# First attention of a two-layer decoder: values as stationary operand, four heads on column tiles, softmax division after the transpose

## The chip, the cores and the metric

The kernel runs on one core of one Trainium2 chip. The metric is the time of one execution on the device in microseconds (us). The kernel before takes 707.44 us, the median of 3 runs (707.2 to 707.47).

## The reference

A decoder of two layers for x of 4 batches x 256 positions x 256 features, in fp32. Each layer has an attention, a small graph attention over a context, and a mixture of experts, with norms between them. The change lies in the first attention of layer 0:

```python
q, k, v = proj(Wq, bq), proj(Wk, bk), proj(Wv, bv)      # 16 heads of 16 features
scores = jnp.einsum('bhqd,bhkd->bhqk', q, k) / math.sqrt(D)
scores = jnp.where(causal[None, None], -jnp.inf, scores) + alibi_bias[None]
probs = jax.nn.softmax(scores, axis=-1)
out = jnp.einsum('bhqk,bhkd->bhqd', probs, v)
return out.transpose(0, 2, 1, 3).reshape(B, S, E) @ Wo.T + bo
```

Beside it stands the first graph attention, whose threshold is the 76th largest of 256 similarities per row; its adjacency is added to x after the attention. Then come a norm, a shared expert, and a router that sends each position to one of eight experts.

## The kernel before, in words

Five engines run their own programs in order and wait for each other on semaphores. The order of work on each is written by hand, as loops over steps n = 16 b + h, one per head h of batch b, 64 in all. SyncE (SP) issues the DMAs, also in order.

**One head.** GpSimd masks the q of one head out of 128 features (`qm`, four buffers, line 527). TensorE (`scores`) makes two fp32 matmuls with `qm` as stationary operand: 128 queries by 128 keys, and the other 128 queries by 256 keys; the block above the diagonal is left out. They go to one of three PSUM banks. VectorE adds the position bias and takes the maximum (L825, L827), ScalarE makes the exponentials and their sums `psums` (L1177, L1179) into one of six buffers `pr`. TensorE transposes the three 128 x 128 blocks (`turn_probs`, step n serves head n-3), ScalarE copies them to `prT` (L1184, two buffers), and TensorE multiplies (`values`, step n serves head n-5): the transposed probabilities are the stationary operand, the 16 columns of v of that head the moving one, so that queries come out on the partitions.

**What TensorE's order is.** In each step: `scores(n)`, `turn_probs(n-3)`, `values(n-5)`. `turn_probs(n)` waits for the exponentials of head n and for ScalarE's copy of head n-2; `scores(n)` for qm and for VectorE's maximum of head n-3.

**VectorE between heads.** The 76th largest value is found in top-k parts (L708, L711), spread over the steps: 16 in batch 0 (in ten of its steps), 16, 14 and 12 in the others (in fourteen).

**The epilogue** of a batch lies in the steps of the next ones; `EPILOGUE` (line 354) gives VectorE's parts with their offset in steps, counted from the batch's last start plus 16. At 7 it takes the reciprocal of the sums and multiplies it into the values (L767, L769). TensorE transposes the result at step 8 (`heads_transposed`) and the adjacency at 9; ScalarE copies the transposed heads rounded to fp32r (`oT_high`, step 9), VectorE takes the rest (part "low", offset 10, L775), and TensorE projects (`heads_out`, step 10) with three one-pass products per block, high x high, high x low, low x high (`product3`). Then VectorE adds the adjacency, the residual, norms, and at offset 21, in step 5 of the batch after next, makes the third norm (L686), for which GpSimd makes a root (`roots_of`, L519) after its step 7. `low_part` follows at offset 24.

GpSimd's program also holds two additions to x per batch (L534, steps 5 and 7) and, in batch 1, the splitting of the shared expert's weights (L510, L514). Behind step 64 come the tail steps with the last heads, the first part of the shared expert (`shared_up(0)`) among them, and then, in this order on TensorE: heads transposed, adjacency transposed, norm transposed, projection, `shared_up(1)` to `(3)`, router.

**Loads.** Eight experts' first weights `gu` are 1 MB each. The last three lie where the similarities and the buffers of this stage were, and are loaded when the last batch is projected and its adjacency added (lines 399 to 402); behind them on SP's queue follow `sd` and eight `dn` of 512 KB.

Of the kernel before, what the change touches and what calls it, by code (L numbers as in the profile page):

```python
# [22 lines left out]
P = 128  # L23
B, S, E = 4, 256, 256
T = B * S // P
TB = S // P
# [7 lines left out]
NSLOT = T + NEXP - 1  # L34
HALF = B * S // 2
# [26 lines left out]
def decoder(nc, a, sorted_in, sorted_out, out):  # L62
    ctx = ExitStack()
    with ctx:
# [48 lines left out]
        at_gu_tail = cursor[0] - 3 * K * 2 * FI * 4  # L113
# [8 lines left out]
        v = sb("v", [P, T, E])  # L122
        awh = sb("awh", [P, 4, K, E], F32R)
        awl = sb("awl", [P, 4, K, E], F32R)
        alibi = sb("alibi", [P, H0, S])
        at_raw = cursor[0]
        aw = sb("aw", [P, 4, K, E])
        cursor[0] = at_raw
        on = sb("on", [P, TB, E])
        oh = sb("oh", [P, K, S], F32R)  # L130
        ol = sb("ol", [P, K, S], F32R)
        adj = sb("adj", [P, TB, S])
        pr = sb("pr", [P, PR, 3 * P])
        prT = sb("prT", [P, 2, 3 * P])
# [5 lines left out]
        brow = sb("brow", [P, 2, E])  # L140
# [9 lines left out]
        qm = sb("qm", [P, QM, S])  # L150

# [134 lines left out]
        o_out, oT_ready, oh_ready, ol_ready, wo_ready = (sem(n) for n in ("o_out", "oT_ready", "oh_ready", "ol_ready", "wo_ready"))  # L286
# [67 lines left out]
        EPILOGUE = ((7, "heads"), (10, "low"), (11, "adjacency"), (12, "residual"), (13, "statistics"), (15, "norm"),  # L354
# [20 lines left out]
        def _(sp):  # L375
# [5 lines left out]
            for w in range(4):  # L381
                sp.dma_start(aw[:, w, :, :], a["aw"][w].rearrange("(k p) n -> p k n", p=P)).then_inc(aw_in[w], 16)
# [6 lines left out]
            for e in range(NEXP - 3):  # L389
                sp.dma_start(gu[:, e], a["gu"][e].rearrange("(k p) n -> p k n", p=P)).then_inc(gu_in, 16)  # L390
# [10 lines left out]
            for e in range(NEXP - 3, NEXP):  # L401
                sp.dma_start(gu[:, e], a["gu"][e].rearrange("(k p) n -> p k n", p=P)).then_inc(gu_in, 16)
# [63 lines left out]
        def _(pool):  # L466
# [30 lines left out]
            for w in range(4):  # L497
# [22 lines left out]

            for n in range(STEPS + TAIL):
                b, h = divmod(n, H0)
                if n < STEPS:
                    if h == 0:
# [3 lines left out]
                                       headmask[:, h % HB:h % HB + 1].broadcast_to([P, S]), ALU.mult)\  # L528
# [142 lines left out]
        def _(dve):  # L671
# [56 lines left out]
            for b in range(B):  # L728
                if b + 1 < B:
                    low_part(b + 1, b + 1)  # L730
                if b < B - 1:
                    topk_parts(TOPK_DONE[0] * b // (B - 1), TOPK_DONE[0] * (b + 1) // (B - 1))
                dve.wait_ge(v_ready, b + 1)
                dve.tensor_tensor(v[:, TB * b:TB * b + TB, :], ps[2][:].rearrange("p (t e) -> p t e", t=TB),
                                  brow[:, 0:1, :].broadcast_to([P, TB, E]), ALU.add).then_inc(v_out, 1)
# [26 lines left out]
            def epilogue(b, part, link):  # L762

                xb = x[:, ds(b * TB, TB), :]
                if part == "heads":
                    dve.wait_ge(p_ready, b * H0 + H0)
                    link(dve.reciprocal(prec[:], psums[:, b % 2]))  # L767
                    dve.wait_ge(pv_ready, b * H0 + H0)
                    dve.tensor_tensor(on[:].rearrange("p t (h d) -> p (t h) d", h=H0),  # L769
                                      ps[4 + b % 2][:].rearrange("p (a d) -> p a d", d=D0),  # L770
                                      flat(prec[:]).unsqueeze(2).broadcast_to([P, TB * H0, D0]),
                                      ALU.mult).then_inc(o_out, 1)
                elif part == "low":
                    dve.wait_ge(oh_ready, b + 1)
                    dve.tensor_tensor(flat(ol[:]), ps[7][:], flat(oh[:]).bitcast(F32), ALU.subtract).then_inc(ol_ready, 1)  # L775
# [34 lines left out]
            for n in range(STEPS + TAIL):  # L810
# [11 lines left out]
                if b == 0:  # L822
                    dve.wait_ge(alibi_ready, h + 1)
                bank = ps[SCORE_BANKS[n % 3]]
                dve.tensor_tensor_reduce(pr[:, n % PR, 0:P], bank[:, 0:P], alibi[:, h, P:2 * P], 1.0, 3.0e38,  # L825
                                         ALU.add, ALU.min, nmax[:, n % PR, 0:1])
                dve.tensor_tensor_reduce(pr[:, n % PR, P:3 * P], bank[:, P:3 * P], alibi[:, h, :], 1.0, 3.0e38,  # L827
# [14 lines left out]
            epilogue(B - 1, "low", link)  # L842
# [267 lines left out]
        def _(act):  # L1110
# [43 lines left out]
            weight_high(3)  # L1154
            distances(8, H0)

            def oT_high(b):
                act.wait_ge(oT_ready, b + 1)
                act.activation(flat(oh[:]), ps[7][:], ACT.Copy).then_inc(oh_ready, 1)
# [6 lines left out]
            for n in range(STEPS + TAIL):  # L1166
                b, h = divmod(n, H0)
                if batch_at(n, 9) is not None:
                    oT_high(batch_at(n, 9))
# [3 lines left out]
                if n < STEPS:  # L1173
                    if h == 0:
                        wait_past(act, o_out, b - 1)
                    act.wait_ge(max_ready, n + 1)
                    act.activation(pr[:, n % PR, 0:P], pr[:, n % PR, 0:P], ACT.Exp, scale=-1.0,  # L1177
                                   bias=nmax[:, n % PR, 0:1], accum_out=psums[:, b % 2, 0, h:h + 1])
                    act.activation(pr[:, n % PR, P:3 * P], pr[:, n % PR, P:3 * P], ACT.Exp, scale=-1.0,  # L1179
                                   bias=nmax[:, n % PR, 1:2], accum_out=psums[:, b % 2, 1, h:h + 1]).then_inc(p_ready, 1)  # L1180
                if 3 <= n < STEPS + 3:
                    act.wait_ge(pT_ready, n - 2)
                    wait_past(act, pv_ready, n - 4)
                    act.activation(prT[:, (n - 3) % 2, :], ps[2 + (n - 3) % 2][:, 0:3 * P], ACT.Copy).then_inc(pT_out, 1)  # L1184
# [4 lines left out]
            oT_high(B - 1)  # L1189
# [165 lines left out]
        def _(pe):  # L1355
# [58 lines left out]
            def heads_transposed(b):  # L1414
                pe.wait_ge(o_out, b + 1)
# [5 lines left out]
                last.then_inc(oT_ready, 1)  # L1421
# [466 lines left out]
```

## Time and profile before

| | |
|---|---|
| median of 3 runs | 707.44 us |
| profiled execution | 703.94 us, span 702.0 us |
| TensorE (PE) busy | 664.7 us, 95% |
| VectorE (DVE) busy | 329.2 us, 47% |
| ScalarE (ACT), GpSimd (POOL) busy | 282.4 us, 243.7 us |
| first attention's steps | 37 to 160 us |
| chain that ended last | PE 77%, DVE 12% |
| dn loads | 512 KB each, 9.6 us from issue to landing |

The span runs from the first to the last instruction of the program; the execution's own time is 1.94 us more. PE is the matmul side of TensorE, PEld its weight loads. A row of the windows view gives a stretch and its length, then each engine's busy time with its number of instructions. In a timeline row an idle time in brackets is that of the engine just before, with what ended it. Equal instructions in a row are merged, with their count; an fp32 matmul shows as two records. A record's length holds its latency, so records of one engine overlap, and what one costs is the distance to the next one's start. The granted clock is a share of 2.4 GHz; 0.5 would be 1.2 GHz throughout.

### The profile page before, as it was taken

The page shows a single profiled execution, that of the slowest core. Times are in us where ns is not written, and L with a number is a line of the kernel's source. Part 1 is how long each engine was busy: PE and PEld are TensorE (multiplying, and loading weights), DVE is VectorE, ACT ScalarE, POOL GpSimd, SP SyncE. Part 2 cuts the span into 40 slices and gives each one's busy share as a digit, 9 for nine tenths or more (in the row PEclk, how much of TensorE's full clock was granted, in tenths as well). Part 3 has the DMA queues.
Part 4 walks back from the last instruction along what each step waited for, and adds up shares of the span by engine and source line. Part 5 has one row for each costly group of instructions (what it writes and reads, how often), then busy time and mean ns, then how long its engine had stood idle before and what let it go on. Part 6 is the DMA issues. An engine that isn't in the chain of part 4 may idle for free.

```text
span 702.0 us, 11094 instructions
## 1 busy us (share of the span) xinstructions
PE 664.7 (95%) x3950; PEld 565.4 (81%) x3950; DVE 329.2 (47%) x956; ACT 282.4 (40%) x612; POOL 243.7 (35%) x240
## 2 busy tenths in 40 slices
PE   8989999998789999987999999999999999988997
PEld 6978979897555666676898889888888888888997
DVE  5989999985411111172111121212121212289898
ACT  6588677852412222154333333333333333620431
POOL 5067543510220000166457353443444412333311
PEclk9999999998999999999999999999999999999999
DMA  8450000003921111024101010101100004000001
GB/s 266 187 173 2 2 1 2 2 1 139 362 100 30 46 45 46 31 61 161 57 23 39 22 37 23 58 23 37 37 22 0 0 1 135 30 1 1 1 16 46
DMA packets 25050, 39.81 MB, mean 57 GB/s; under 512 B 3184, under 2 KB 17712, under 8 KB 24880
## 3 DMA queue, kind: packets, MB, share of 16 engines
q1 hardware_dynamic: 24240, 37.17, 16.0%
q0 software_dynamic: 768, 2.10, 0.9%
q8 instruction: 25, 0.41, 0.2%
q14 instruction: 17, 0.14, 0.1%
HBM read 33.23 MB, written 6.03 MB: 56 GB/s over the span
## 4 chain that ended last, share of the span: by engine, by line
PE 77%; DVE 12%; ACT 3%; POOL 3%; issue 3%; DMA 1%; DVEq 0%; POOLq 0%; ACTq 0%
PE banks L1358 12%; PE banks L1360 12%; PE banks L1359 12%; PE banks L1569 7%; PE banks L1674 4%; PE banks L1663 4%; PE banks L1585 4%; PE banks L1453 2%; PE banks L1446 2%; PE banks L1732 2%; PE banks L1675 2%; PE banks L1664 2%; PE banks L1445 2%; DVE xn L686 2%; PE banks L1466 1%
## 5 line engine op out<-in xcount | busy, mean ns | idle before, releaser
L950 DVE TENSOR_TENSOR masked<-banks,decay 128x768 f32<-128x768 f32 x32 | 30.6, 957 | 152.7 <-PE banks L1664 152.7
L604 POOL TENSOR_TENSOR square_sum<-square_sum,squares 128x512 f32<-128x512 f32 x32 | 41.1, 1285 | 130.1 <-ACT squares L1276 130.1
L1358 PE MATMUL banks<-xh,wh 128*128 128x512 f32 x192 | 78.1, 407 | 1.4 <-DVE xl L696 1.4
L1360 PE MATMUL banks<-xh,wl 128*128 128x512 f32 x192 | 75.1, 391 | 0.0
L1359 PE MATMUL banks<-xl,wh 128*128 128x512 f32 x192 | 75.0, 390 | 0.0
L527 POOL TENSOR_TENSOR qm<-qT,headmask 128x256 f32<-128x256 f32 x64 | 39.7, 624 | 51.0 <-PE banks L1446 50.9
L1569 PE MATMUL banks<-gu,xgT 128*128 x120 | 54.2, 594 | 1.8 <-ACT xgT L1210 1.8
L957 DVE SCALAR_TENSOR_TENSOR heads<-gd,banks 128x512 f32 (+1 forms) x32 | 22.0, 688 | 63.6 <-PE banks L1675 63.6
L1276 ACT ACTIVATE squares<-banks 128x512 f32<-128x512 f32 x32 | 19.1, 598 | 64.5 <-DVE heads L957 64.5
L1358 PEld LDWEIGHTS banks<-xh,wh 128*128 128x128 f32 x192 | 36.2, 188 | 7.9 <-DVE xl L696 1.7
L1360 PEld LDWEIGHTS banks<-xh,wl 128*128 128x128 f32 x192 | 36.0, 188 | 8.1
L1569 PEld LDWEIGHTS banks<-gu,xgT 128*128 128x128 f32 x120 | 22.6, 190 | 24.6 <-issue 24.0
L1359 PEld LDWEIGHTS banks<-xl,wh 128*128 128x128 f32 x192 | 36.2, 189 | 6.4
L1358 PE MATMUL banks<-vh,xh 128*128 128x256 f32 x128 | 37.7, 294 | 1.1 <-ACT vd L1270 1.1
L1446 PE MATMUL banks<-kT,qm 128*128 128x256 f32 x128 | 38.2, 380 | 0.0
L1674 PE MATMUL banks<-masked,vd 128*128 128x256 f32 x128 | 38.2, 380 | 0.0
L1663 PE MATMUL banks<-qd,kd 128*128 128x256 f32 x128 | 38.1, 379 | 0.0
L1177 ACT ACTIVATE pr<-pr,nmax 128x128 f32<-128x128 f32 x64 | 25.5, 399 | 29.2 <-DVE nmax L827 29.1
L899 DVE TENSOR_TENSOR rh<-banks,rgate 128x512 f32<-128x512 f32 x15 | 10.4, 691 | 57.2 <-PE banks L1578 36.8
L1359 PE MATMUL banks<-vl,xh 128*128 128x256 f32 x128 | 36.2, 283 | 0.0
L1360 PE MATMUL banks<-vh,xl 128*128 128x256 f32 x128 | 36.2, 282 | 0.0
L1453 PE MATMUL banks<-ident,pr 128*128 128x128 f32 x192 | 32.0, 276 | 3.8 <-ACT prT L1184 3.4
(276 smaller groups left out, 1834.1 us busy)
## 6 DMA issues: line engine op xcount, KB each, us to landing
gu<-in_gu SPq DMA_DIRECT2D x8, 1024.0 KB, 9.7
head_raw<-in_heads SPq DMA_DIRECT2D x16, 384.0 KB, 3.0
dn<-in_dn SPq DMA_DIRECT2D x8, 512.0 KB, 9.6
v_raw<-in_vpairs SPq DMA_DIRECT2D x8, 256.0 KB, 2.6
wo<-in_wo SPq DMA_DIRECT2D x1, 2048.0 KB, 7.7
sorted_in<-zero_row SPq DMA_DIRECT2D x15, 128.0 KB, 3.5
xg<-sorted_in SPq DMA_DIRECT2D x15, 128.0 KB, 2.2
sorted_out<-yb SPq DMA_DIRECT2D x15, 128.0 KB, 1.7
```

Of the source, the lines that this page charges most:

```text
L527: pool.tensor_tensor(qm[:, n % QM, :], qT[:, h // HB, ds(b * S, S)], headmask[:, h % HB:h % HB + 1].broadcast_to([P, S]), ALU.mult)\
L604: pool.tensor_tensor(square_sum[:, half], square_sum[:, half], squares[:, half], ALU.add)\
L950: dve.tensor_tensor(masked[:, p], banks[:, 4:6, 0:S + P], decay[:, ds(h, 1), :].broadcast_to([P, TB, S + P]), ALU.mult).then_inc(masked_re ...
L1358: pe.matmul(dst, lh, rh, start=first, stop=False)
L1359: pe.matmul(dst, lh, rl, start=False, stop=False)
L1360: return pe.matmul(dst, ll, rh, start=False, stop=last)
L1446: pe.matmul(bank[:, P:3 * P], qm[:, n % QM, P:2 * P], kT[:, h // HB, ds(b * S, S)], start=True, stop=True).then_inc(s_ready, 1)
L1453: last = pe.transpose(ps[2 + n % 2][:, i * P:(i + 1) * P], pr[:, n % PR, i * P:(i + 1) * P], ident[:])
L1569: last = pe.matmul(ps[1 + 4 * (j % 2) + bank][:], xgT[:, j % 2, k, :], gu[:, ds(e, 1), k, bank * FI:(bank + 1) * FI], start=(k == 0), stop ...
L1585: last = pe.matmul(ps[4][:, 0:E], rhT[:, j % 2, m, :], dn[:, ds(e, 1), m, :], start=(m == 0), stop=(m == FB - 1))
L1663: pe.matmul(ps[4 + j][:, 0:S], kd[:, i, c0:c0 + P], qd[:, i, c0:c0 + S], start=True, stop=True)
L1674: pe.matmul(ps[6 + p][:, j * S:(j + 1) * S], vd[:, t, i * D1:(i + 1) * D1], masked[:, p, j, 0:S], start=True, stop=False)
```

## The change

**Values.** v becomes two arrays, `v_even` and `v_odd`, with the columns of every second head set to zero. For a group of four heads that are all even or all odd (`TURN` orders the heads 0, 2, 4, 6, 1, 3, 5, 7), 32 columns of v, one head's 16 and 16 zeros, are the stationary operand and the transposed probabilities, 256 and then 128 columns, the moving one. Each head's output goes to 32 partitions of its own, so the four heads stand side by side on the array's column tiles. Features come out on the partitions, as the projection needs them; the odd group is added to the even one in PSUM. `values` runs once per four heads, at the step of the fourth; `prT` has eight buffers.

**Division.** VectorE's reciprocal moves to step 3. GpSimd spreads it over each head's 16 features (`spread_sums`, before qm of step 4), TensorE transposes that to bank 7 (`sums_spread`, step 8), VectorE copies it and multiplies it into the values (offset 9).

**Projection.** ScalarE's copy and VectorE's "low" part go; `heads_out` makes four fp32 matmuls with the unsplit weight, before the adjacency's transposes; after the last step it also stands before the norm's. The split of that weight goes from ScalarE and GpSimd.

**Room.** v_odd and the larger `prT` lie in the place of a fourth expert's weights, so four (`LATE`) instead of three are loaded after the stage. GpSimd sets the zeros before its first root; VectorE writes v in two halves.

```diff
-        EPILOGUE = ((7, "heads"), (10, "low"), (11, "adjacency"), (12, "residual"), (13, "statistics"), (15, "norm"),
+        EPILOGUE = ((3, "sums"), (9, "heads"), (11, "adjacency"), (12, "residual"), (13, "statistics"), (15, "norm"),
...
+            for half, dst in ((1, v_even), (0, v_odd)):
+                pool.memset(dst[:].rearrange("p t (i s d) -> p (t i) s d", s=2, d=D0)[:, :, half, :], 0.0).then_inc(consts, 1)
...
+            def spread_sums(b):
+                pool.wait_ge(sums_ready, 2 * b + 1)
+                pool.tensor_tensor(on[:].rearrange("p t (h d) -> p (t h) d", d=D0),
+                                   flat(prec[:]).unsqueeze(2).broadcast_to([P, TB * H0, D0]),
+                                   ones[:, 0:1].unsqueeze(2).broadcast_to([P, TB * H0, D0]), ALU.mult).then_inc(sums_ready, 1)
+
             for n in range(STEPS + TAIL):
                 b, h = divmod(n, H0)
+                if batch_at(n, 4) is not None:
+                    spread_sums(batch_at(n, 4))
...
-                if part == "heads":
+                if part == "sums":
                     dve.wait_ge(p_ready, b * H0 + H0)
-                    link(dve.reciprocal(prec[:], psums[:, b % 2]))
-                    dve.wait_ge(pv_ready, b * H0 + H0)
-                    dve.tensor_tensor(on[:].rearrange("p t (h d) -> p (t h) d", h=H0),
-                                      ps[4 + b % 2][:].rearrange("p (a d) -> p a d", d=D0),
-                                      flat(prec[:]).unsqueeze(2).broadcast_to([P, TB * H0, D0]),
-                                      ALU.mult).then_inc(o_out, 1)
-                elif part == "low":
-                    dve.wait_ge(oh_ready, b + 1)
-                    dve.tensor_tensor(flat(ol[:]), ps[7][:], flat(oh[:]).bitcast(F32), ALU.subtract).then_inc(ol_ready, 1)
+                    dve.reciprocal(prec[:], psums[:, b % 2]).then_inc(sums_ready, 1)
+                elif part == "heads":
+                    dve.wait_ge(sums_turned, b + 1)
+                    dve.wait_ge(pv_ready, (b + 1) * H0 // NG)
+                    dve.tensor_copy(flat(oT[:]), ps[7][:]).then_inc(o_out, 1)
+                    dve.wait_ge(o_out, 2 * b + 1)
+                    dve.tensor_tensor(flat(oT[:]), ps[4 + b % 2][:], flat(oT[:]), ALU.mult).then_inc(o_out, 1)
...
             def heads_out(b):
-                pe.wait_ge(ol_ready, b + 1)
+                pe.wait_ge(aw_in[3], 16)
+                pe.wait_ge(o_out, 2 * b + 2)
                 for t in range(TB):
                     for k in range(K):
-                        tc = slice(t * P, (t + 1) * P)
-                        last = product3(ps[7][:, t * E:(t + 1) * E], oh[:, k, tc], ol[:, k, tc],
-                                        awh[:, 3, k, :], awl[:, 3, k, :], k == 0, k == K - 1)
+                        last = pe.matmul(ps[7][:, t * E:(t + 1) * E], oT[:, k, t * P:(t + 1) * P], awo[:, k, :],
+                                         start=(k == 0), stop=(k == K - 1))
...
+            def values(g):
+                b, k, odd = g // 4, g // 2 % 2, g % 2
+                pe.wait_ge(pT_out, NG * (g + 1))
+                if g % 4 == 0:
+                    wait_past(pe, o_out, 2 * b - 2)
+                    wait_past(pe, adj_summed, b - 1)
+                vb, bank = (v_even, v_odd)[odd], ps[4 + b % 2]
+                for q0, t, part in ((0, 0, slice(0, 2 * P)), (P, 1, slice(2 * P, 3 * P))):
+                    for u in range(NG):
+                        c0 = k * P + u * 2 * D0
+                        last = pe.matmul(bank[u * 2 * D0:(u + 1) * 2 * D0, k * S + q0:(k + 1) * S],
+                                         vb[:, b * TB + t, c0:c0 + 2 * D0], prT[:, (NG * g + u) % (2 * NG), part],
+                                         start=(t == 0 and not odd), stop=(t == 1 and odd == 1))
+                last.then_inc(pv_ready, 1)
...
-                if 5 <= n < STEPS + 5:
-                    values(n - 5)
+                if 5 <= n < STEPS + 5 and (n - 5) % NG == NG - 1:
+                    values((n - 5) // NG)
...
-                for offset, stage in ((8, heads_transposed), (9, adjacency_transposed), (10, heads_out)):
+                for offset, stage in ((8, sums_spread), (10, heads_out), (10, adjacency_transposed)):
```

## Rows read from the trace of the kernel before

**Rows 1.** Windows, first attention; PE, PEld, DVE, ACT, POOL busy; PEclk, DMA share, GB/s.

```profile
38.16:61.97 23.81, 22.63 (x170) 20.04 (x169) 22.41 (x114) 19.50 (x76) 13.86 (x22) 1.00 0.36 125
61.97:92.86 30.89, 30.67 (x241) 28.05 (x239) 27.94 (x130) 23.30 (x86) 19.27 (x26) 1.00 0.01 2
92.86:124.50 31.64, 30.20 (x234) 27.28 (x234) 30.02 (x129) 22.84 (x83) 12.89 (x20) 1.00 0.01 2
124.50:152.51 28.01, 27.11 (x216) 24.89 (x214) 25.97 (x119) 21.06 (x78) 9.89 (x15) 1.00 0.01 1
160.29:167.87 7.58, 5.67 (x25) 5.28 (x26) 3.92 (x7) 2.09 (x4) 0.00 (x0) 0.55 0.00 0
```

**Rows 2.** Waits of VectorE, 36 to 160 us: who for whom, us, times, longest.

```profile
DVE pr L825 <- PE banks L1446: 6.1, 13, 1.1
DVE ol L775 <- ACT oh L1159: 0.7, 2, 0.5
```

**Rows 3.** Timeline of TensorE, one head: start, us, engine, line, operation, shapes, count.

```profile
62.68 0.47 PE L1445 MATMUL banks<-kT,qm 128*128 128x128 f32 x2
62.98 0.60 PE L1446 MATMUL banks<-kT,qm 128*128 128x256 f32 x2
63.42 0.49 PE L1453 MATMUL banks<-ident,pr 128*128 128x128 f32 x3
63.75 0.29 PE L1462 MATMUL banks<-v,prT 128*128 128x16 f32 x2
64.33 0.47 PE L1445 MATMUL banks<-kT,qm 128*128 128x128 f32 x2
```

**Rows 4.** Timeline, heads 14 and 17 on VectorE, transposes between; idle in brackets.

```profile
59.57 0.27 DVE L825 CUSTOM_DVE_ANT_0 pr<-banks,alibi 128x128 f32<-128x128 f32 x1
...
61.74 0.52 PE L1453 MATMUL banks<-ident,pr 128*128 128x128 f32 x3 [0.28 <-ACT prT L1184]
...
63.62 0.29 DVE L825 CUSTOM_DVE_ANT_0 pr<-banks,alibi 128x128 f32<-128x128 f32 x1 [0.23 <-PE banks L1446]
```

**Rows 5.** Timeline of VectorE in batch 2, steps 3 to 7.

```profile
98.80 0.27 DVE L825 CUSTOM_DVE_ANT_0 pr<-banks,alibi 128x128 f32<-128x128 f32 x1
...
100.13 0.28 DVE L825 CUSTOM_DVE_ANT_0 pr<-banks,alibi 128x128 f32<-128x128 f32 x1
...
101.35 1.09 DVE L686 TENSOR_SCALAR xn<-x,mv,rstd 128x256 f32<-128x256 f32 x2
...
104.92 0.33 DVE L767 RECIPROCAL prec<-psums 128x32 f32<-128x32 f32 x1
```

**Rows 6.** Timeline of GpSimd in batches 1 and 2.

```profile
62.48 1.27 POOL L514 TENSOR_TENSOR sgl<-shared_raw,sgh 128x512 fp32r<-128x512 f32 x1
...
67.69 0.73 POOL L534 TENSOR_TENSOR x<-x,brow 128x256 f32<-128x256 f32 x1
68.63 0.61 POOL L527 TENSOR_TENSOR qm<-qT,headmask 128x256 f32<-128x256 f32 x1 [0.21 <-PE banks L1446]
69.20 1.04 POOL L510 TENSOR_TENSOR suh<-shared_raw,ones 128x512 fp32r<-128x512 f32 x1
...
98.28 0.71 POOL L519 TENSOR_TENSOR rstd<-ve,mhalf 128x2 f32<-128x2 f32 x1
```

**Rows 7.** Timeline of the tail: VectorE, TensorE, SyncE's queue.

```profile
160.29 0.69 DVE L769 TENSOR_TENSOR on<-banks,prec 128x512 f32<-128x512 f32 x1 [3.55 <-PE banks L1466]
...
164.93 0.56 PE L1358 MATMUL banks<-awh,oh 128*128 128x256 f32 x1
...
167.64 0.45 PE L1358 MATMUL banks<-xh,sgh 128*128 128x512 f32 x1
167.87 1.41 SPq L402 DMA_DIRECT2D gu<-in_gu  x3
...
169.91 15.63 SPq L405 DMA_DIRECT2D dn<-in_dn  x8
...
202.94 0.44 PE L1558 MATMUL banks<-ident,xg 128*128 128x128 f32 x2 [1.41 <-DVE hT L801]
```

More of the change, by code:

```diff
@@ L34 @@
 NSLOT = T + NEXP - 1
+LATE = 4
+NG = 4
+TURN = (0, 2, 4, 6, 1, 3, 5, 7)
 HALF = B * S // 2
@@ L150, in decoder @@
         qm = sb("qm", [P, QM, S])
+        prT = sb("prT", [P, 2 * NG, 3 * P])
+        v_odd = sb("v_odd", [P, T, E])
+        assert cursor[0] <= at_gu_tail + LATE * K * 2 * FI * 4
         cursor[0] = at_xh
@@ L285, in decoder @@
         pT_ready, pT_out, pv_ready = sem("pT_ready"), sem("pT_out"), sem("pv_ready")
-        o_out, oT_ready, oh_ready, ol_ready, wo_ready = (sem(n) for n in ("o_out", "oT_ready", "oh_ready", "ol_ready", "wo_ready"))
+        o_out, sums_turned, sums_ready, wo_ready = (sem(n) for n in ("o_out", "sums_turned", "sums_ready", "wo_ready"))
         epi_step, topk_step, tanh_ready, adj_ready, adjT_ready, adj_summed, mask_step = (
@@ L388, in _ @@
             sp.dma_start(nw[:], a["nw"]).then_inc(nw_in, 16)
-            for e in range(NEXP - 3):
+            for e in range(NEXP - LATE):
                 sp.dma_start(gu[:, e], a["gu"][e].rearrange("(k p) n -> p k n", p=P)).then_inc(gu_in, 16)
@@ L400, in _ @@
             sp.wait_ge(adj_summed, B)
-            for e in range(NEXP - 3, NEXP):
+            for e in range(NEXP - LATE, NEXP):
                 sp.dma_start(gu[:, e], a["gu"][e].rearrange("(k p) n -> p k n", p=P)).then_inc(gu_in, 16)
@@ L496, in _ @@
             root(3, 1)
-            for w in range(4):
+            for w in range(3):
                 pool.wait_ge(awh_ready, w + 1)
@@ L733, in _ @@
                 dve.wait_ge(v_ready, b + 1)
-                dve.tensor_tensor(v[:, TB * b:TB * b + TB, :], ps[2][:].rearrange("p (t e) -> p t e", t=TB),
-                                  brow[:, 0:1, :].broadcast_to([P, TB, E]), ALU.add).then_inc(v_out, 1)
+                for s_, dst in ((0, v_even), (1, v_odd)):
+                    halves = [ap.rearrange("p t (i s d) -> p t i s d", s=2, d=D0)[:, :, :, s_, :] for ap in
+                              (dst[:, TB * b:TB * b + TB, :], ps[2][:].rearrange("p (t e) -> p t e", t=TB),
+                               brow[:, 0:1, :].broadcast_to([P, TB, E]))]
+                    last = dve.tensor_tensor(halves[0], halves[1], halves[2], ALU.add)
+                last.then_inc(v_out, 1)
             dve.wait_ge(slopes_in, 16)
@@ L841, in _ @@
             epilogue(B - 2, "third norm", link)
-            epilogue(B - 1, "low", link)
             shared_hidden(0)
@@ L1412, in _, with sums_spread @@
                 project(b)
-            def heads_transposed(b):
-                pe.wait_ge(o_out, b + 1)
+            def sums_spread(b):
+                pe.wait_ge(sums_ready, 2 * b + 2)
                 pe.wait_ge(xl_ready, min(B + b, 2 * B - 2))
@@ L1420, in heads_transposed @@
                                             on[:, t, k * P:(k + 1) * P], ident[:])
-                last.then_inc(oT_ready, 1)
+                last.then_inc(sums_turned, 1)
             def adjacency_transposed(b):
@@ L1454, in turn_probs @@
                 last.then_inc(pT_ready, 1)
-            def values(n):
-                b, h = divmod(n, H0)
-                pe.wait_ge(pT_out, n + 1)
-                if h == 0:
-                    wait_past(pe, o_out, b - 1)
-                c0, bank = h * D0, ps[4 + b % 2]
-                pe.matmul(bank[:, c0:c0 + D0], prT[:, n % 2, 0:P], v[:, ds(b * TB, 1), c0:c0 + D0],
-                          start=True, stop=True)
-                pe.matmul(bank[:, E + c0:E + c0 + D0], prT[:, n % 2, P:2 * P], v[:, ds(b * TB, 1), c0:c0 + D0],
-                          start=True, stop=False)
-                pe.matmul(bank[:, E + c0:E + c0 + D0], prT[:, n % 2, 2 * P:3 * P], v[:, ds(b * TB + 1, 1), c0:c0 + D0],
-                          start=False, stop=True).then_inc(pv_ready, 1)
+            def values(g):
[12 more added lines that the diff above has]
+                last.then_inc(pv_ready, 1)
             pe.wait_ge(q_out, B)
@@ L1472, in _ @@
             pe.wait_ge(sim_out, B)
+            pe.wait_ge(consts, 3)
             def shared_down(half):
```

53 lines of the change are left out of this document (25 added, 28 removed).

## Prediction

> **What bounds the kernel now.** I read the page first: TensorE is busy 95% of the span, so everything seems to hang on it. The windows, cut where VectorE starts a batch of the first attention [rows 1], show another picture there: TensorE and VectorE are both nearly full. VectorE's idle time is 23.81 - 22.41 = 1.40 us in batch 0, 2.95 in batch 1, 1.62 in batch 2, 2.04 in batch 3: 8.0 us in all. That is the most the stage can lose while VectorE's work stays, whatever is saved on TensorE. The view of waits names what stands behind it: 6.1 us, 13 times, for score matmuls, 0.7 for ScalarE's copy of the heads [rows 2]; the rest, 0.3 a batch, are short gaps, which I take to stay. The timelines then show why VectorE waits.
>
> TensorE's step for one head [rows 3]: scores from 62.68 to 63.42 (0.74), three transposes to 63.75 (0.33), three value matmuls with 16 moving columns to 64.33 (0.58); 1.65 us. VectorE starts its head 0.94 us after TensorE starts its scores (62.68 to 63.62, rows 3, 4).
>
> A loop through three engines matters more [rows 4]. TensorE works in order, and at step n the transposes of head n-3 wait until ScalarE has copied head n-5, which it does behind the exponentials of head n-2. VectorE starts head 14 at 59.57; the transposes begin at 61.74, released by that copy, 2.17 us later; then come the values, the next scores at 62.68, head 17 at 63.62. So what stands between transposes and next scores comes on top: head n+1 starts no earlier than head n-2 plus 3.46 us plus the value work (4.05 here, with 0.59 of values). VectorE's own three steps there are 4.05 less 0.23 idle, 3.82.
>
> **Value matmuls.** Removed: 3 per head, 0.58 us, 2.3 for four heads. Added once per four heads: eight fp32 matmuls, each of two records as now. A record with 256 moving columns takes 0.22 us (two from 62.98 to 63.42, rows 3), one with 128 columns 0.11 (three transposes in 0.33). One after the other: 4 x 2 x (0.22 + 0.11) = 2.64. All four tiles side by side: 0.66. No matmul of the trace uses column tiles, so these are the bounds. The two records of one matmul use the same columns and must follow each other; only the second record of one head can lie beside the first of the next. That chain has 5 slots of 0.22 and 4 of 0.11, 1.54 us. Entering and leaving it may cost up to 0.16 each (a 128-column matmul lasts 0.27 us, 0.49 for three less two starts of 0.11, and yields one every 0.11). I take V = 1.8, next to the chain; bounds 0.66 and 2.64 + 0.3 = 2.9.
>
> Here the Trainium skill speaks against the change: "TensorEngine Tiling (Array Packing)", section "Key Properties", says that changing the tiling mode, not just the tile, drains the engine. No row here shows such a change; by the rule the full 0.3 us is paid per group, V = 1.85, and the sum below grows by 0.2.
>
> TensorE's work for four heads falls from 6.6 to 4 x 1.07 + 1.8 = 6.1 us, but the values now stand in one lump, in every fourth step, between transposes and scores. By the loop that step needs 3.46 + 1.8 = 5.26 us for three VectorE steps. Where VectorE has 3.82 (batch 1, first group) it idles 1.44 instead of 0.23. In batch 0, twelve steps share 22.41 - 4 x 0.6 us, three of them 5.0 on average and more in the ten that hold all its sixteen top-k parts: next to nothing.
>
> **Softmax sums.** VectorE's reciprocal (0.33 us, rows 5) moves from step 7 to step 3 of the next batch, and GpSimd spreads it before it makes qm for step 4. GpSimd's operations of this size take 1.04 (times ones, the same form) to 1.27 us [rows 6]; I take 1.1. GpSimd works in order: behind the spread stand qm of steps 4 to 7, two additions to x, and the root that VectorE's third norm in step 5 needs. In batch 2 VectorE would start the reciprocal at 98.80 [rows 5]. Then 0.33, 0.07 for the semaphore, spread 1.1, qm 0.57 (68.63 to 69.20, rows 6), 0.05: scores start at 100.92, VectorE's head 0.9 later at 101.8. VectorE's own work is done at 98.80 + 0.35 + 1.33 = 100.48 (its step: 98.80 to 100.13). **Idle 1.4 us, in each of batches 1 to 3** (1.3 with 1.04, 1.5 with 1.27). That GpSimd runs up to four heads ahead of TensorE does not help: qm of step 4 itself stands behind the spread.
>
> In batches 2 and 3 the root is late next: spread done at 100.3, four qm 2.3, two additions 1.45, root 0.71: 104.8. VectorE has finished step 4 at 101.8 + 1.33 = 103.1 and waits 1.7 for its third norm (now it starts that at 101.35, rows 5, and finds the root made from 98.28 on, rows 6). Batch 1 has no third norm, but the value group of step 4 lies behind the late scores: 100.92 + 0.74 + 0.35 + V + 0.94, in batch 2's times 104.75, against 103.1: 1.65 idle.
>
> **Rest of the epilogue.** VectorE gets a copy and a product in place of a product (0.69 us, rows 7) and a low part of the same size: equal, within 0.1. The group of step 8 and the spread transposes (0.44) behind it set the product: 2.17 + 0.35 + 1.8 + 0.44 + 0.07 = 4.8 us after a head's start, against three VectorE steps of 1.4: 0.6 idle in batch 1, and 0.1 where the low part of the third norm (0.7) stands among them. Output projection: twelve one-pass matmuls of 256 columns (12 x 0.11 = 1.3) become four of two records, 8 x 0.22 = 1.75; VectorE meanwhile has its copy, its product and two heads to do. The waits behind the old projection and its copy go; they are part of the 8.0. ScalarE loses a copy per batch and, like GpSimd, one weight split; both run beside the others. v written as two halves costs VectorE one more start, some 0.1 in each of four projections: +0.3, while qm of the first head comes earlier. The memsets run before GpSimd's first root, in its idle time; uncovered they would cost 1 us at most.
>
> **Sum for the stage,** in VectorE's idle time. Batch 0: 1.40 to 0.6 (its first fill stays), -0.8. Batch 1: 2.95 to 0.3 + 1.44 + 1.4 + 1.65 + 0.6 = 5.4, +2.45. Batch 2: 1.62 to 0.3 + 1.4 + 1.7 + 0.1 = 3.5, +1.9. Batch 3: the same against 2.04, +1.5. Start: +0.3. Total **+5.4**.
>
> **Tail.** Now VectorE is let go by the last values at 160.29; the projection (164.93 to 167.64) ends a stretch with a granted clock of 0.55, mostly at 1.2 GHz [rows 1, 7]. New: two lumps, 3.6 us against 5 x 0.58 for the last five heads, so 0.7 later, 160.95; then transposes 0.44, copy and product 1.5, projection 1.75, two sets of transposes 0.9. The shared projection, now at 167.64, starts at 165.5 with 2.4 GHz, and at 168.6 with 1.2 (matmuls twice as long). VectorE's residual stands behind a low part that TensorE's last transposes release, 1.4 us later: it gains 0.5 or loses 2. The routing needs both. The middles are -1.3 and +1.4; I take -0.4, 2.4 GHz being a little likelier, since TensorE then waits less often there.
>
> **DMA.** A fourth expert's megabyte moves behind the stage, on SP's queue ahead of sd and dn. From 167.87 to the last dn issue at 185.54 plus its 9.6 us to landing (page) are 27.3 us for 7.5 MB, 3.6 per MB: the end moves from 195.1 to 198.8, and TensorE needs the weights at 202.94, where it waits for VectorE's hT [rows 7]. Hidden, with 4 us to spare; uncovered, up to 3.6.
>
> Sum: 5.4 - 0.4 = **+5.0**. The profiled execution takes 703.94 (span 702.0 and 1.94 around it), so 708.9; the median of the runs is 3.5 above it, so 712.4; I say 712.
>
> **Rivals.**
> (1) *The column tiles don't run side by side* (the change doesn't do what it says): V = 2.9. Batch 1: 0.3 + 2.5 + 1.4 + 2.75 + 1.7 = 8.65, +5.7; batches 2 and 3 +3.1 and +2.7 (step 8 then costs 1.2); batch 0 -0.3, start +0.3, tail +1.8 (two longer lumps): +13, 720.5. For it: no row shows two matmuls streaming at once; records overlap by their latency alone.
> (2) *All four tiles overlap:* V = 1.0 with its ends. Batch 1: 0.3 + 0.64 + 1.4 + 0.85 = 3.2, +0.25; batches 2 and 3 +1.8 and +1.4, as the root sets them; batch 0 -0.8, start +0.3, tail -2.0: +1.0, 708.4. Against it: two records on the same columns. The Trainium skill, "TensorE: Matmul & The Clock Gate", section "Part 3: Packing small matmuls", gives a pack the span of one matmul plus about 4 ns per further tile; no run here shows it, and this rival is what it would make of the change.
> (3) *Faster: the spread is hidden.* Place: step 4 of batches 1 to 3. It decides from the point where the reciprocal is ready 1.4 us (batch 1) or 3.1 us (2 and 3) before VectorE runs out of scores and roots. For it: VectorE waits little in batches 2 and 3 now, so TensorE and GpSimd run ahead there. Against: the lead ends at qm of step 4. Then batch 1: 0.3 + 1.44 + 1.3 + 0.6 = 3.6, +0.65; batches 2 and 3 0.7 each, -0.9 and -1.3; batch 0 -0.8, start +0.3, tail -0.4: -2.5, 705.
>
> **Numbers.** Forecast 47%, own range 709 to 715 (V from 1.54 to 2.1, either clock in the tail); rival 1 15%, rival 2 16%, rival 3 22%. A measurement of this kernel tells 0.2%, 1.4 us, from no change: faster is below 706.0, slower above 708.9. Faster: most of rival 3, a quarter of rival 2, a little of the forecast: 0.25. Same: 0.17. Slower: 0.58. The range from 703.5 to 718.5 leaves out rival 1 and the case in which rivals 2 and 3 meet.
>
> **What would show it.** VectorE idle in front of step 4's reduction in batches 1 to 3, behind scores that waited for qm; the third norm waiting for GpSimd's root; idle at steps 17 and 21; value records that lie beside each other in pairs. Wrong if VectorE's idle time over the four batches falls below 8 us, or if GpSimd's spread ends before TensorE has run out of qm.

## The result, and the profile after

The changed kernel takes 710.04 us (median of 8 runs) against 707.32 for the kernel before (8 runs): a ratio of 1.005, with a 95% interval from 1.003 to 1.007, so 2 to 5 us slower. The profiled execution takes 709.4 us, its span is 707.5, 5.5 more than before. The two medians are only 2.7 us apart. The profiled execution of the kernel before, 703.94 us, is shorter than each of its 54 runs on record (704.12 at the least), so a comparison of the two profiles overstates the loss; in which of their rows is not shown.

TensorE is 15 us less busy than before (664.7), and the kernel is slower. First the page: busy times, and the granted clock in 40 slices of 17.7 us, in tenths.

```profile
PE 649.8 (92%) x3806; PEld 532.8 (75%) x3806; DVE 328.7 (46%) x960; ACT 279.7 (40%) x607; POOL 246.9 (35%) x245
...
PEclk9999989999999999999999999999999999999999
```

The windows, cut like [rows 1] where VectorE starts a batch (columns as there); the last one is the tail, from VectorE's part of the last heads to about its residual.

```profile
39.10:61.77 22.67, 18.48 (x135) 12.91 (x135) 22.05 (x113) 19.11 (x75) 12.94 (x20) 1.00 0.38 128
61.77:93.66 31.89, 27.07 (x214) 19.81 (x215) 27.39 (x129) 22.78 (x86) 19.36 (x26) 0.95 0.00 1
93.66:126.87 33.21, 26.89 (x199) 19.93 (x198) 29.32 (x129) 22.43 (x83) 13.35 (x21) 0.90 0.01 1
126.87:156.74 29.87, 23.83 (x173) 17.39 (x171) 25.98 (x119) 20.84 (x78) 11.01 (x17) 0.94 0.00 1
164.14:171.94 7.80, 6.24 (x25) 5.22 (x26) 3.83 (x8) 0.97 (x2) 0.00 (x0) 0.78 0.00 0
```

Against [rows 1], batch 0 is 1.1 us shorter, batches 1 to 3 are 1.0, 1.6 and 1.9 longer: +3.3 for the stage. TensorE now idles in all of them, and the granted clock, 1.00 before, is 0.90 to 0.95 in batches 1 to 3. VectorE's idle time is 0.62, 4.50, 3.89 and 3.89: 12.9 us against 8.0. (Its busy time is 1.6 us less than before; what that comes from was not traced.) The waits of VectorE, as in [rows 2], say where the idle time lies:

```profile
DVE pr L846 <- PE banks L1462: 9.0, 7, 2.1
DVE xn L704 <- POOL rstd L528: 2.0, 2, 1.3
DVE xl L714 <- ACT xh L1133: 0.7, 1, 0.7
```

Thirteen short waits for scores have become seven, four of them over 1.5 us, and two new ones stand behind GpSimd's root. The border in batch 2, from the timeline (engine, line, operation, shapes, idle time before it and its releaser), answers [rows 5]:

```profile
99.42 0.33 DVE L789 RECIPROCAL prec<-psums 128x32 f32<-128x32 f32 x1
...
103.19 0.29 DVE L846 CUSTOM_DVE_ANT_0 pr<-banks,alibi 128x128 f32<-128x128 f32 x1 [2.14 <-PE banks L1462]
...
105.24 1.02 DVE L704 TENSOR_SCALAR xn<-x,mv,rstd 128x256 f32<-128x256 f32 x2 [0.75 <-POOL rstd L528]
...
99.84 1.04 POOL L533 TENSOR_TENSOR on<-prec,ones 128x512 f32<-128x512 f32 x1 [9.96 <-DVE prec L789]
100.83 1.19 POOL L545 TENSOR_TENSOR qm<-qT,headmask 128x256 f32<-128x256 f32 x2
...
101.50 0.79 PE L1461 MATMUL banks<-kT,qm 128*128 128x128 f32 x2 [3.14 <-POOL qm L545]
102.09 1.06 PE L1462 MATMUL banks<-kT,qm 128*128 128x256 f32 x2
```

GpSimd has been idle for 9.96 us when the reciprocal comes; qm of step 4, which it could have made in that time, is made after the spread. TensorE idles 3.14 us for it, and the scores then take twice as long as in [rows 3] (0.59 between the two starts instead of 0.30): 1.2 instead of 2.4 GHz. VectorE starts 1.69 us after the scores, not 0.94, and then idles another 0.75 us for the root.

The groups of values on TensorE, one at full clock and one behind the border. The first three rows are the same group, cut 0.04, 0.28 and 1.3 us after its start:

```profile
54.71 0.42 PE L1483 MATMUL banks<-prT,v_odd 128*32 128x256 f32 x4
...
54.71 0.64 PE L1483 MATMUL banks<-prT,v_odd 128*32 128x256 f32 x8
...
54.71 0.86 PE L1483 MATMUL banks<-prT,v_odd 128*32 128x256 f32 x16
55.49 0.49 PE L1461 MATMUL banks<-kT,qm 128*128 128x128 f32 x2
...
103.72 1.51 PE L1483 MATMUL banks<-prT,v_odd 128*32 128x256 f32 x16
```

Four records start within 20 ns, eight by 0.26 us; the next scores start 0.78 us after the group. The four tiles run side by side.

The tail and the loads, to be held against [rows 7]; the last row is of the view of DMA issues, with the size and the us from issue to landing:

```profile
164.14 0.69 DVE L793 COPY oT<-banks 128x512 f32<-128x512 f32 x1 [3.17 <-PE banks L1435]
...
165.70 3.49 PE L1452 MATMUL banks<-awo,oT 128*128 128x256 f32 x8 [1.60 <-DVE oT L795]
...
170.73 0.69 DVE L714 TENSOR_TENSOR xl<-banks,xh 128x512 fp32r<-128x512 f32 x1 [3.93 <-ACT xh L1133]
...
171.94 0.68 DVE L803 TENSOR_TENSOR x<-banks,x 128x512 f32<-128x512 f32 x1
...
188.41 8.81 PE L1502 MATMUL banks<-sd,hT 128*128 128x256 f32 x32
...
174.29 0.51 SPq L409 DMA_DIRECT2D sd<-in_sd  x1
...
sd<-in_sd SPq DMA_DIRECT2D x1, 512.0 KB, 13.4
```

The projection takes 3.5 us, at 1.2 GHz. Everything from the routing to 203 us is 3.9 later than before, 0.3 more come at 325 us, and the last 1.25 us of the span's 5.5 at 647 us, in the second layer, which the change does not touch. TensorE waits 2.60 us there for VectorE in both profiles; the windows of 2 us behind that wait, the first of the kernel before, the second of the changed one:

```profile
644.00:646.00 2.00, 2.00 (x19) 2.00 (x18) 1.83 (x9) 0.00 (x0) 0.00 (x0) 1.00 0.00 0
```

```profile
648.30:650.30 2.00, 2.00 (x12) 2.00 (x12) 1.83 (x9) 0.00 (x0) 0.00 (x0) 0.56 0.00 0
```

The same wait, once with the clock at 2.4 GHz behind it and once at 1.2 (12 matmuls instead of 19). No step of the change reaches so far.

### The profile page after: what moved, and what is told of

Its sections match the earlier page's. It is cut to its first block, busy times and chain, and to the rows that moved or that the text cites. A ratio compares the mean times of both kernels' runs of the same rounds, so it can differ in the third digit from the quotient of the medians.

```text
span 707.5 us, 10810 instructions
## 1 busy us (share of the span) xinstructions
PE 649.8 (92%) x3806; PEld 532.8 (75%) x3806; DVE 328.7 (46%) x960; ACT 279.7 (40%) x607; POOL 246.9 (35%) x245
## 4 chain that ended last, share of the span: by engine, by line
PE 67%; DVE 17%; issue 7%; POOL 4%; ACT 3%; DMA 1%; SPq 0%; POOLq 0%; DVEq 0%; ACTq 0%
PE banks L1373 11%; PE banks L1375 10%; PE banks L1374 10%; PE banks L1589 7%; PE banks L1694 4%; PE banks L1683 4%; PE banks L1605 4%; PE banks L1752 2%; PE banks L1695 2%; PE banks L1684 2%; DVE xn L704 2%; DVE work L729 2%; DVE stats L695 2%; DVE top L726 2%; PE banks L1462 2%
## 5 line engine op out<-in xcount | busy, mean ns | idle before, releaser
L1469 PE MATMUL banks<-ident,pr 128*128 128x128 f32 x192 | 33.5, 286 | 13.4 <-ACT prT L1200 12.9
L1469 PEld LDWEIGHTS banks<-ident,pr 128*128 128x128 f32 x192 | 23.5, 146 | 28.3 <-ACT pr L1193 22.8
L1462 PE MATMUL banks<-kT,qm 128*128 128x256 f32 x128 | 40.0, 395 | 0.0
```

Of the source, the lines that this page charges most:

```text
L1462: pe.matmul(bank[:, P:3 * P], qm[:, n % QM, P:2 * P], kT[:, h // HB, ds(b * S, S)], start=True, stop=True).then_inc(s_ready, 1)
L1469: last = pe.transpose(ps[2 + n % 2][:, i * P:(i + 1) * P], pr[:, n % PR, i * P:(i + 1) * P], ident[:])
```

## The experiments

My theory: the column tiles are a gain, and the loss is the border, where the spread holds up GpSimd's qm and, behind the wait, the clock is at 1.2 GHz. Rivals: the change of the array's tiling itself; the start and the tail; the fourth megabyte. All times are medians; ratios are to the kernel before on the same chip (707.02 us for the first four, 706.46 for the others). Lines are counted in each kernel by itself, so they differ by a few.

**Spread later.**

```diff
-                if batch_at(n, 4) is not None:
-                    spread_sums(batch_at(n, 4))
+                at = batch_at(n, 4) if n >= STEPS else batch_at(n, 8)
+                if at is not None:
+                    spread_sums(at)
```

> The changed kernel with one move: GpSimd spreads the reciprocals of a batch before qm of step 8 instead of step 4 (the last batch as it was); the reciprocal itself stays in step 3. Theory border (the loss is the spread that holds up qm, and the half clock of TensorE after it): VectorE's idle time at the borders of batches 1 to 3 (1.54 + 2.02, 2.14 + 0.75 + 0.58, 2.14-like: 1.59 + 1.28 + 0.70 us, 10.6 in all) goes, some 2 to 3 us of it come back as short waits for the group of values in the steps after; 709.4 falls to about 702 (700 to 705), which is faster than the kernel before. Theory column tiles (the loss is the change of the array's tiling itself): nothing moves, 709 to 710. Theory ends (the loss is in the start and the tail): under 1 us moves.

Measured: 704.37 us (12 runs), ratio 0.9975 (0.9953 to 0.9998). Waits of VectorE from 38 to 155 us, and GpSimd in batch 2:

```profile
DVE pr L847 <- PE banks L1463: 2.2, 5, 0.6
DVE xl L715 <- ACT xh L1134: 0.7, 1, 0.7
...
95.59 0.71 POOL L528 TENSOR_TENSOR rstd<-ve,mhalf 128x2 f32<-128x2 f32 x1
97.05 1.04 POOL L533 TENSOR_TENSOR on<-prec,ones 128x512 f32<-128x512 f32 x1 [0.75 <-DVE prec L790]
98.05 0.61 POOL L546 TENSOR_TENSOR qm<-qT,headmask 128x256 f32<-128x256 f32 x1
```

The same operations, in another order: the root and qm of four more steps are made before the reciprocal comes. The waits for scores fall from 9.0 to 2.2 us, those for the root are gone, and the changed kernel is now slightly faster than the one before. So the spread's place at the border was more than the whole loss.

**One tile after the other.**

```diff
-                for q0, t, part in ((0, 0, slice(0, 2 * P)), (P, 1, slice(2 * P, 3 * P))):
-                    for u in range(NG):
+                for u in range(NG):
+                    for q0, t, part in ((0, 0, slice(0, 2 * P)), (P, 1, slice(2 * P, 3 * P))):
```

> The changed kernel with the eight value matmuls of a group in another order: both matmuls of one head, then those of the next, instead of one matmul of each of the four heads and then the other. If matmuls start in program order and one tile's matmuls follow each other (the chain that the prediction counted with), only the last record of a head (0.11 us) lies beside the next head's first: a group takes about 4 x 0.66 - 3 x 0.11 = 2.3 us instead of 0.8, and with V = 2.3 the prediction's own sum gives some 4 to 6 us more than the changed kernel: 713 to 716. If the four tiles take their matmuls each for itself, whatever the order they come in, a group stays at 0.8 us and the time at 709 to 710.

Measured: 710.52 us, ratio 1.0067 (1.0042 to 1.0092), overlapping the changed kernel's 1.003 to 1.007. A group of it, cut 0.05 us after its start and whole, and VectorE's waits at steps 20 and 21, to be held against a later experiment:

```profile
53.97 0.44 PE L1483 MATMUL banks<-prT,v_odd 128*32 128x256 f32 x4
...
53.97 0.88 PE L1483 MATMUL banks<-prT,v_odd 128*32 128x256 f32 x16
54.78 0.49 PE L1461 MATMUL banks<-kT,qm 128*128 128x128 f32 x2
...
69.53 0.29 DVE L846 CUSTOM_DVE_ANT_0 pr<-banks,alibi 128x128 f32<-128x128 f32 x1 [2.27 <-PE banks L1462]
...
72.22 0.29 DVE L846 CUSTOM_DVE_ANT_0 pr<-banks,alibi 128x128 f32<-128x128 f32 x1 [1.38 <-PE banks L1462]
```

Still four records within 0.04 us, and 0.81 us for the group. The first matmul of the second head is issued behind the 128-column matmul of the first head and starts 0.44 us ahead of it. The tiles take their matmuls each for itself; the chain of the prediction does not exist in either order.

**Order of the tail.** The root of batch 2 goes ahead of the last spread; the transposes use banks 0 and 2, and `shared_up(2)` waits for the adjacency's sum.

```diff
             sums_spread(B - 1)
-            heads_out(B - 1)
             adjacency_transposed(B - 1)
-            pe.wait_ge(sh_ready, 1)
             transpose_norm(2 * B - 2, B - 2)
+            heads_out(B - 1)
...
-            epilogue(B - 1, "heads", link)
             epilogue(B - 2, "third norm", link)
+            epilogue(B - 1, "heads", link)
             shared_hidden(0)
+            epilogue(B - 1, "adjacency", link)
             low_part(2 * B - 2, B - 2)
-            for part in ("adjacency", "residual", "statistics", "norm", "add norm"):
+            for part in ("residual", "statistics", "norm", "add norm"):
```

> The changed kernel with another order behind the last step: GpSimd's root for batch 2 ahead of its last spread, VectorE's third norm of batch 2 in its wait for the spread sums, and TensorE's transposes of the adjacency and of that norm (in banks 2 and 0) ahead of the projection instead of behind it. Theory tail: the low part of that norm no longer stands between the projection and the residual, so the residual starts at about 169.3 instead of 171.9 and the second shared projection at 169.2 or before instead of 169.8; 1 to 2.5 us of this reach the end: 707 to 708.5. Rival: the routing is bound by TensorE's shared projections, which start 0.6 us earlier: under 0.7 us.

Measured: 707.56 us (12 runs), ratio 1.001 (0.9986 to 1.0033), 2.5 us less than the changed kernel. TensorE's projection and first expert, VectorE's residual:

```profile
165.74 1.97 PE L1457 MATMUL banks<-awo,oT 128*128 128x256 f32 x8 [0.73 <-DVE oT L799]
...
167.82 0.69 DVE L807 TENSOR_TENSOR x<-banks,x 128x512 f32<-128x512 f32 x1 [0.43 <-PE banks L1457]
...
203.76 5.39 PE L1594 MATMUL banks<-gu,xgT 128*128 x8 [0.57 <-ACT xgT L1230]
```

With work in its wait (0.73 us idle instead of 1.60) TensorE makes the projection at 2.4 GHz, 1.97 instead of 3.49 us, and the residual comes 4.1 us earlier, more than the 2.6 expected; the last head comes at 156.78, as in the changed kernel (156.74). In this profile 1.7 of it go again at the first expert, whose eight records take 5.39 us, at 1.2 GHz, where the changed kernel's take 3.70.

**Work in the wait at the border.**

```diff
+                if n < STEPS and n > H0 and n % H0 == 4:
+                    for _ in range(6):
+                        pe.matmul(ps[7][:, 0:S], kT[:, 0, 0:P], kT[:, 0, 0:S], start=True, stop=True)
                 if n < STEPS:
                     scores(n)
```

> The changed kernel with six fp32 matmuls of 256 columns (kT by kT, into bank 7, which is free there; 6 x 0.44 us at full clock) on TensorE ahead of the scores of step 4 in batches 1 to 3, in the place of its wait for qm. It prices the clock apart from the wait. If the half clock behind the wait costs as much as the wait (values of the group at 1.07 instead of 0.78 us, transposes and scores twice as long, so that VectorE is idle again in step 5), the granted clock stays at 1.0 there, VectorE's second idle time at the border goes (2.0 us in batch 1, 0.6 in batch 2), and the time falls by 2 to 4 us, to 706 to 708. If the wait for qm alone counts, it stays at 709 to 710.5, since the six matmuls add up to 0.7 us where the wait is 1.95.

Measured: 707.9 us (10 runs), ratio 1.0024 (0.9999 to 1.0049). VectorE at the border of batch 2, and TensorE there:

```profile
100.94 0.29 DVE L846 CUSTOM_DVE_ANT_0 pr<-banks,alibi 128x128 f32<-128x128 f32 x1 [1.41 <-PE banks L1462]
...
103.71 1.32 DVE L704 TENSOR_SCALAR xn<-x,mv,rstd 128x256 f32<-128x256 f32 x2 [1.47 <-POOL rstd L528]
...
99.97 0.49 PE L1461 MATMUL banks<-kT,qm 128*128 128x128 f32 x2 [0.55 <-POOL qm L545]
...
101.16 0.86 PE L1483 MATMUL banks<-prT,v_odd 128*32 128x256 f32 x16
```

The granted clock is 1.00 in all four batches. At full clock the wait ahead of step 4 is the 1.41 us of the prediction, to be read beside the 2.14 above, and the root comes 1.47 late; in batch 1 the first wait rises from 1.54 to 1.92 (the six matmuls are longer than TensorE's wait there) and the second falls from 2.02 to 0.66. VectorE's waits for scores and root fall from 11.0 to 9.5 us, the median by 2, though its interval overlaps the changed kernel's 1.003 to 1.007. So by the trace the half clock is about 1.5 us of the border's cost, and the order on GpSimd the rest.

**Both moves.** The diffs of the first and the third experiment together.

> Both moves together on the changed kernel: the spread before qm of step 8 (e1_spread_later) and the other order behind the last step (e3_tail_order). They lie in different stretches, so if each is what it was taken for, the gains add: 710.0 - 5.6 - 2.5 = 702 (700.5 to 703.5), 0.7% below the kernel before. If the tail's gain was paid back by what follows (the routing and the loads behind it), it stays at e1's 704.4.

Measured: 697.82 us (6 runs), ratio 0.9888 (0.9869 to 0.9906): the fastest kernel here, 1.1% below the one before.

```profile
62.26:91.08 28.82, 25.61 (x215) 18.69 (x213) 27.67 (x129) 22.51 (x85) 19.47 (x26) 1.00 0.01 2
91.08:120.69 29.61, 24.49 (x197) 18.04 (x197) 29.22 (x130) 22.49 (x83) 14.08 (x21) 1.00 0.01 2
120.69:147.43 26.74, 21.93 (x171) 16.23 (x169) 25.73 (x119) 20.81 (x77) 11.04 (x16) 1.00 0.00 1
```

These windows are batches 1 to 3: 2.1, 2.0 and 1.3 us shorter than in [rows 1], with VectorE idle 1.15, 0.39 and 1.01. The residual follows VectorE's last head by 11.1 us instead of 15.2. The gain is 4 us more than the sum I expected. Part of that may be the tail, whose 4.1 in the traces were taken for 2.5; but 1.3 of them go again in this profile between the residual and the first expert (37.2 us, against 35.9 with the later spread alone). An execution with the old tail can lose more there than the profile of the later spread shows: with the spread before step 6 (below) the residual follows the last head by 16.9 us. What the rest is, is open; the mean granted clock is also higher here (0.9888 over the runs, 0.9864 with the later spread alone). The tail's order is no part of the change and could be given to the kernel before, which was not run.

**The values twice.**

```diff
-                for q0, t, part in ((0, 0, slice(0, 2 * P)), (P, 1, slice(2 * P, 3 * P))):
+                for r, q0, t, part in [(r, *o) for r in range(2) for o in
+                                       ((0, 0, slice(0, 2 * P)), (P, 1, slice(2 * P, 3 * P)))]:
...
-                                         start=(t == 0 and not odd), stop=(t == 1 and odd == 1))
+                                         start=(t == 0 and not odd and r == 0), stop=(t == 1 and odd == 1 and r == 1))
```

> The changed kernel with every value matmul issued twice (the second pass adds to the first, so the attention's values come out doubled). A group then takes about 0.66 + 0.8 = 1.45 us instead of 0.8, nearer to the 1.8 that the prediction took. It tests the loop that the prediction put V into: if V beyond what VectorE's steps hide becomes its idle time, step 17 waits 1.35 instead of 0.7 us and step 21 2.7 instead of 2.0, batches 2 and 3 change by under 0.5 (GpSimd's root sets them), and the time rises by 1.4 to 2.5 us over the changed kernel: 711.5 to 712.5. If the group lies beside VectorE's work wherever it stands, nothing moves: 709.5 to 710.5.

Measured: 713.94 us (4 runs), ratio 1.0094 (1.0073 to 1.0114). TensorE around a group, and VectorE's waits, at steps 20 and 21 of batch 1 and in all:

```profile
53.93 1.51 PE L1484 MATMUL banks<-prT,v_odd 128*32 128x256 f32 x32
55.36 0.49 PE L1461 MATMUL banks<-kT,qm 128*128 128x128 f32 x2
...
70.11 0.29 DVE L846 CUSTOM_DVE_ANT_0 pr<-banks,alibi 128x128 f32<-128x128 f32 x1 [2.27 <-PE banks L1462]
...
73.43 0.29 DVE L846 CUSTOM_DVE_ANT_0 pr<-banks,alibi 128x128 f32<-128x128 f32 x1 [2.01 <-PE banks L1462]
...
DVE pr L846 <- PE banks L1462: 10.4, 8, 2.3
```

V is 1.43, and the time rises by 0.4%, 3 us, a little more than expected. Step 17 waits 1.33 us, as the loop says (1.35). Step 21 seems not to follow: its wait stays at the changed kernel's 2.0. But step 20 waits 2.27 here and 1.54 there, where its scores still ran at 2.4 GHz; in the experiments tile by tile and on the tail's order, where the values are made once, step 20 waits 2.27 and 2.26, and step 21 then 1.38 and 1.41. Against these the second pass costs 0.6 us at step 21, as it does at step 17. The loop's price holds at both.

**Spread before step 6.** As the first experiment, with 6 for 8.

> The changed kernel with the spread before qm of step 6, between the changed kernel (step 4) and e1_spread_later (step 8). It tells the two things apart that stand behind the spread on GpSimd. qm: the score matmuls of step 6 wait for the reduction of step 3 anyway, about 1.5 us after the reciprocal, and qm comes 2.1 us after it: 0.6 us late for TensorE, which is two heads ahead of VectorE, so nothing for VectorE. The root of the third norm: it stands behind step 7, so about 1.1 + 2 x 0.57 + 1.45 + 0.7 + 0.4 = 4.8 us after the reciprocal, where VectorE wants it after 3.3 to 4: 0.8 to 1.5 us idle in batches 2 and 3. If both hold: 705.5 to 707.5. If qm alone counts: 704 to 705. If the place hardly matters: 709 to 710.

Measured: 705.1 us (10 runs), ratio 0.9967 (0.9947 to 0.9988).

```profile
DVE xn L705 <- POOL rstd L528: 2.3, 2, 1.1
DVE pr L847 <- PE banks L1463: 1.4, 3, 0.6
```

The trace does what was expected: no wait for qm, 1.15 us for the root in each of batches 2 and 3. The time misses the 705.5 and cannot be told from the 704.37 of step 8. Between the profiles (707.82 us here, 700.88 with step 8) the last head comes 2.2 us later than with step 8, and the rest of the difference lies behind it; at the same mean clock, 0.990, the runs differ as well (medians of 704.3 and 701.1 us), but more of these runs had a high clock, for which I have no reason.

**Five megabytes late.** LATE = 5.

> The changed kernel with five experts' first weights loaded behind the stage instead of four (one constant, LATE). One more megabyte takes about 2.0 to 3.6 us on the queue ahead of sd and dn. If the loads are hidden as the prediction counted (the last dn landed some 4 us ahead of the first expert), the time stays at 709.5 to 710.5 and TensorE's wait ahead of the first expert (3.9 us before, VectorE's hT and ScalarE's copy as its releasers) keeps its length. If the fourth megabyte was on the path already, the fifth adds 2 to 3.6 us: 712 to 714.

Measured: 712.8 us (4 runs), ratio 1.0096 (1.0081 to 1.0112), 0.46% or 3.3 us above the changed kernel.

```profile
189.83 9.68 PE L1502 MATMUL banks<-sd,hT 128*128 128x256 f32 x32 [1.62 <-DMA sd<-in_sd]
```

Neither expectation names the place. Not the expert waits but the shared expert's second half, which needs `sd` from the same queue, 20 us before the first expert (210.14). The changed kernel starts it at 188.41 without a wait; its sd is issued at 174.29 and takes 13.4 to landing: 187.7. The fourth megabyte is hidden, with 0.7 us to spare. The profile shows 2.3 of the 3.3 us: these matmuls start 1.43 us later than in the changed kernel and take 9.68 us instead of 8.81, and the first expert comes at 210.14 instead of 207.86.

## Why the prediction came out

The time lay within its range and the sign was right. That does not hold for the steps: two errors cancelled, and part of the agreement is luck. The sum was +5.0 us, and the medians differ by 2.7. The forecast was added to one profile and then raised by 3.5 us, the distance of the kernel before from its own profile; the changed kernel's median lies 0.6 above its profile. The measured 710.0 is nearer to rival 2's 708.4 than to the 712.

**V failed.** I took 1.8 us from the chain of pairs: "only the second record of one head can lie beside the first of the next". It is 0.78. Rival 2 was right that all four tiles overlap, with its 1.0, and I gave it 16%. The rule of the Trainium skill that stands there ("TensorE: Matmul & The Clock Gate", "Part 3: Packing small matmuls", the span of one matmul plus about 4 ns per further tile) agrees with the trace but for the size of the step, 6.6 ns here. I should have weighed it higher than my own reading of two records on the same columns: other tiles have other columns. My own lower bound, four tiles side by side at 0.66 and some 0.1 at the ends, was the value.

**Mode change, overestimated.** I took up to 0.16 us at either end from rows, 0.3 when both are paid. The Trainium skill ("TensorEngine Tiling (Array Packing)", "Key Properties") says that a change of the tiling mode drains the engine. The trace agrees that a change costs something: the group starts 0.2 us after the last full-array transpose does, and the next scores 0.2 after the group's last record does, where the full-array transposes follow each other at 0.11: some 0.1 us at each end.

**Border, right in kind and, at full clock, in size.** 1.4 us ahead of step 4: measured 1.54, 2.14 and 1.59 in batches 1 to 3, and 1.41 with the clock kept up. The root, 1.7: 0.75 and 1.28, and 1.47 with the clock kept up. What I left out is TensorE's clock: behind its own wait (1.95 us in batch 1, 3.14 in batch 2) its next matmuls run at 1.2 GHz, at once in batch 2 and from the group of values on in batch 1. The 0.94 us from scores to VectorE came from a row at full clock and is 1.69 behind the wait in batch 2.

**So the two errors met.** VectorE's idle time by the prediction was 0.6 + 5.4 + 3.5 + 3.5 = 13.0 us and is 12.9. Batch 1, where V counts twice, was forecast at +2.45 us of idle time and has +1.55; batches 2 and 3, forecast at +1.9 and +1.5, have +2.27 and +1.85. The border's half clock, about 1.5 us, was not in the sum. Step 17 (1.44) is 0.71, and step 25 (0.6) is nothing. Step 21 (1.65) is 2.02, for the other reason: the prediction's own chain with V = 0.78 gives 0.63, and with the clock kept up it is 0.66. The stage grows by less than its idle time, 3.3 us and not 4.9, since VectorE is 1.6 us less busy, which the sum did not have.

**Tail.** -0.4 forecast, with either clock as a bound; the residual is 4.0 us late where the last head is 4.2 late, so -0.2. The shorter groups gave 2 us, and the projection at 1.2 GHz took 1.6 of them.

**Start.** +0.3 forecast, 0.94 in this profile (39.10). Seven of the experiments have the same code up to the stage and start VectorE there at 38.33 to 39.44 us, against 38.16 in the one profile of before: all are later, but by 0.2 to 1.3 us, and with one profile of before it can't be said whether +0.3 was too little.

**Loads.** Hidden, as forecast, but for a wrong reason: the margin was 0.7 us, not 4. I counted to the last `dn` and did not ask who needs `sd`.

**Rival 3** (spread hidden, faster) was the right direction for a better kernel: it needed the reciprocal early, and the later spread reached the same from the other side.

## What to carry to other kernels

Where an engine prepares inputs some steps ahead (qm here), an operation that waits for a late result belongs behind the steps it runs ahead, not where its result is first thought of: moving one line by four steps was worth 0.75% and turned a loss of 0.5% into a gain of 0.25%. What the packing of the array is worth by itself was not measured. A wait on TensorE can cost twice, once as the wait and once as the half clock behind it, so a price that is read at full clock can be too low behind a new wait. For a load moved to a later place, list every consumer of that queue; the nearest one decides, not the last.

## What the hardware showed that I had not expected

Matmuls on different column tiles do not wait for each other in program order: with the heads issued one after the other, all four long matmuls ran ahead of the short one issued between them, in every group.

The granted clock goes with the time of a run in one kernel and not in another. The runs with the later spread take a median of 701.1 us at a mean clock of 0.990, 702.9 at 0.988, 704.2 at 0.986, 705.9 at 0.984, and 707.1 in the one run at 0.983. The kernel before, on the same chip, takes from 705.43 to 713.98 us in 13 runs that all have 0.990, so the clock is not all of it. The same wait of TensorE in the second layer (2.60 us) had either clock behind it, so a single profile's gain or loss behind a wait can be a matter of chance; here 1.25 of 5.5 us were.
